# A graph-attention stage that stores its running sums, takes moments of two tiles at once and scatters its finished rows itself

**Trace summary.** The page is one execution under the profiler, slowest core; times in us unless marked ns, Lnnn a source line. Parts: engine busy times, 40 slices in busy tenths (PEclk is TensorE's granted clock), DMA queues, the critical chain, the costliest instruction groups (busy, mean ns, idle before and its releaser), DMA issues. The chain is left out here.

```text
span 4230.7 us, 89278 instructions
## 1 busy us (share of the span) xinstructions
PE 3230.3 (76%) x17532; PEld 2573.2 (61%) x17532; DVE 3073.6 (73%) x10677; ACT 2563.0 (61%) x6036; POOL 2387.4 (56%) x2527
## 2 busy tenths in 40 slices
PE   4899954554999999799999677667598858840787
PEld 2699952222788888677777555455388835530565
DVE  7888854444565665688888699999877788830998
ACT  0577742222566666688888587878777736630576
POOL 0255537776334434588888755555365436656465
PEclk9999975555999999899999888887799979975899
DMA  2588842232444444899999433333344347753343
GB/s 73 157 236 236 236 133 90 93 94 80 146 160 159 165 164 161 257 319 318 318 316 319 149 99 100 99 99 100 95 132 125 108 122 230 232 162 95 110 137 110
DMA packets 334415, 691.09 MB, mean 163 GB/s; under 512 B 69671, under 2 KB 179426, under 8 KB 334265
## 3 DMA queue, kind: packets, MB, share of 16 engines
q1 hardware_dynamic: 266697, 524.97, 39.4%
q0 software_dynamic: 67568, 164.67, 12.8%
HBM read 356.09 MB, written 344.69 MB: 166 GB/s over the span
## 5 line engine op out<-in xcount | busy, mean ns | idle before, releaser
L1131 POOL TENSOR_TENSOR mlp_r_parts<-mlp_r,mlp_r_parts 128x500 fp32r<-128x500 f32 x200 | 254.0, 1270 | 405.3 <-ACT mlp_r_parts L1117 396.9
L1270 PE MATMUL nodes_xp<-w_self,nodes_x3T 128*125 128x256 f32 x1600 | 415.4, 389 | 43.6 <-DVE nodes_elu L1371 42.3
L825 PE MATMUL gram<-gin_both,gin_am 125*128 125x257 f32 x404 | 204.2, 660 | 203.8 <-DVE gin_both L808 203.8
L1270 PEld LDWEIGHTS nodes_xp<-w_self,nodes_x3T 128*125 128x125 f32 x1600 | 268.8, 188 | 106.9 <-ACT nodes_x3T L1311 38.7
L1156 DVE BATCH_NORM_STATS2 mlp_stats<-mlp_y 128x500 f32 (+1 forms) x200 | 136.2, 681 | 253.0 <-ACT mlp_y L1107 253.0
L1070 PE MATMUL mlp_y<-mlp_hT,mlp_w 128*128 128x500 f32 x1200 | 296.5, 396 | 1.6 <-DVE mlp_hT L1150 0.8
L825 PEld LDWEIGHTS gram<-gin_both,gin_am 125*128 125x128 f32 x404 | 117.2, 320 | 290.8 <-issue 272.2
L1070 PE MATMUL mlp_y<-mlp_r_parts,mlp_w 128*128 128x500 f32 x1200 | 287.3, 388 | 0.8 <-ACT mlp_y L1107 0.8
L583 PE MATMUL gram<-rank_xc 125*128 125x257 f32 (+1 forms) x1600 | 279.1, 328 | 0.0
L184 POOL DMA_INDIRECT by_src<-rank_recs,rank_place x100 | 98.0, 980 | 311.5 <-DVE rank_recs L523 311.1
L583 PEld LDWEIGHTS gram<-rank_xc 125*128 125x128 f32 x1600 | 249.3, 191 | 22.4
(11 more groups left out here) (456 smaller groups left out, 11173.0 us busy)
## 6 DMA issues: line engine op xcount, KB each, us to landing
B<-mlp_y SPq DMA_DIRECT2D x100, 500.0 KB
nodes_y<-B SPq DMA_DIRECT2D x100, 500.0 KB
B<-nodes_u SPq DMA_DIRECT2D x100, 462.0 KB
rank_xin<-x SPq DMA_DIRECT2D x100, 448.0 KB
B<-rank_xc SPq DMA_DIRECT2D x100, 448.0 KB
mlp_h<-B SPq DMA_DIRECT2D x100, 448.0 KB
nodes_x<-x SPq DMA_DIRECT2D x100, 448.0 KB
out<-nodes_out SPq DMA_DIRECT2D x100, 448.0 KB
```

The costliest lines, as they stand in the source:

```text
L825: mm = pe.matmul(gram[:, m, 0:F + 1], am[:, s, 128 * m:128 * m + 128], both[:, s, 0:F + 1], start=False, stop=True, skip_group_check=True)
L1131: pool.tensor_tensor(rp[:, s, 1, m, :], r[:, s, m, :], rp[:, s, 0, m, :], ALU.subtract).then_inc(s_rp, 1)
L1270: pe.matmul(xp[:, b, j, :], x3T[:, s, k, P * j:P * j + P], w_self[:, k, 0:F], start=(k == 0), stop=False)
```

**Timings so far.**

| what | us |
|---|---|
| time, median of 3 runs | 4246.7 (4239.03 to 4248.12) |
| profiled execution, its own time | 4233.51 |
| span of the profiled execution | 4230.7 |
| TensorE busy | 3230.3 (76%) |
| VectorE busy | 3073.6 (73%) |
| ScalarE busy | 2563.0 (61%) |
| GpSimd busy | 2387.4 (56%) |
| `gat_edges`: VectorE's first and last running sum | 2409.4, 3024.2 |
| `gat_edges`: last finished row stored from | 3049.3 |

**Task.**

```python
# L1 (GAT), 4 heads of 64, over 12500 edges; n = nodes
h = x @ Wh
s = (h @ a1)[src] + (h @ a2)[dst]
e = exp(-leaky_relu(s, 0.2))
hp = segment_sum(e[:, None] * h[dst], src, n) / segment_sum(e, src, n)
out = elu(elu(hp))
# around it: x = norm(x + layer(x)), the next layers take x, and rows of the result go to out
# L2: attention over edges by dst, L3: GAT with self loops
```

**Change tried.**

`gat_edges` stores every `acc` to a scratch tensor and, once, gathers the row at each partition's last leading edge into `lead`; an index beyond the bound leaves a zero. The per-tile `keep_lead` is gone. Source scores are no longer clipped by two four-wide steps but read from PSUM in the addition. `bn_stats` reads two tiles at once, interleaved, and its mean and sum of squares are used directly, without aggregation; the steps behind it run once for a pair of tiles. The lags of the norm steps grow (ScalarE's last from 11 + 3 to 15 + 3). Finished rows are scattered to `out` by `gat_edges`, and `attention_sums` neither loads nor scatters them.

```diff
 # gat_edges, GpSimd
+            kept = Rows(ph, pool, T * P)
+            def put_out(at):
+                s = at.slot(RING)
+                pool.wait_ge(s_out, at.count(1, 1))
+                final.scatter(d["out"], meta["write"][:, at.col], out_all[:, s, :], s_wo[s])
...
+            def fetch_lead(at):
+                if not at.is_lead:
+                    return
+                pool.wait_ge(s_start, 1)
+                for k in range(RING):
+                    pool.wait_ge(s_ka[k], 32 * (T // RING))
+                kept.gather_within(lead_all[:, :], env["A"].rearrange("t p f -> (t p) f"), lead_ix[:, :], s_seen)
...
-            run_unrolled(pool, [(11, put_both), (0, fetch)], T + 1, LONG)
+            run_unrolled(pool, [(13, put_both), (18, put_out), (4, fetch_lead), (0, fetch)], T + 1, LONG)
 # SyncE: keep_out (out to G3) replaced by keep_acc (acc to A)
+                    sp.dma_start(env["A"][at.col, a:a + n, :].rearrange("o p f -> (o p) f"), acc[a:a + n, s, :]).then_inc(s_ka[s], 16)
 # TensorE
-            run_stages(pe, [(2, carry_over), (7, product), (6, turn_x3), (1, project), (0, turn_rows)], T + 1, **stages)
+            run_stages(pe, [(2, carry_over), (9, product), (8, turn_x3), (1, project), (0, turn_rows)], T + 1, **stages)
 # ScalarE: Ln and Exp of a pair of tiles in rsqrt2 and rsqrt3; norm2 and norm_out only apply them
-            run_stages(act, [(2 + AHEAD, weights), (3 + AHEAD, exps1), (8 + AHEAD, exps3), (3 + AHEAD, exps2),
-                             (6 + AHEAD, copy_x3), (5 + AHEAD, norm2), (AHEAD, copy_rows), (11 + AHEAD, norm_out)],
+            run_stages(act, [(2 + AHEAD, weights), (3 + AHEAD, exps1), (10 + AHEAD, exps3), (3 + AHEAD, exps2),
+                             (8 + AHEAD, copy_x3), (5 + AHEAD, rsqrt2), (7 + AHEAD, norm2), (AHEAD, copy_rows),
+                             (13 + AHEAD, rsqrt3), (15 + AHEAD, norm_out)],
                        T + 1, **stages)
 # VectorE
-                dve.tensor_scalar(low[:, s, n:HW], hp[:, b, n:HW], xs[:, l, F:F + 1], 0.0, ALU.mult, ALU.min).then_inc(s_low, 1)
...
-                dve.scalar_tensor_tensor(out=hg[:, s, n:HW], in0=hp[:, b, n:HW], scalar=xs[:, l, F:F + 1], in1=low[:, s, n:HW],
-                                         op0=ALU.mult, op1=ALU.max).then_inc(s_hs, 1)
...
-                dve.tensor_tensor(sc[:, s, 0, :], hg[:, s, F:F + H1], hg[:, s, F + H1:HW], ALU.add).then_inc(s_sc0, 1)
+                dve.scalar_tensor_tensor(out=sc[:, s, 0, :], in0=hp[:, at.slot(2), F + H1:HW], scalar=xs[:, at.slot(LONG), F:F + 1],
+                                         in1=hg[:, s, F:F + H1], op0=ALU.mult, op1=ALU.add).then_inc(s_sc0, 1)
...
+                wait(dve, s_ka[s], at.uses(RING, 32))
                 if at.is_lead:
-                    dve.wait_ge(s_lead, T)
+                    dve.wait_ge(s_seen, 16)
...
-            @edges_only
-            def keep_lead(at):
...
+            @pairs_only
+            def stats(at):
+                p = both(at)
+                dve.wait_ge(s_u, at.count(1, 1))
+                wait(dve, s_nm, at.uses(PAIR, 1, 1 - RING // PAIR))
+                dve.bn_stats(st[:, p, :].rearrange("p j n -> p (j n)"), u[:, p, :].rearrange("p j f -> p f j")).then_inc(s_st, 1)
 # variances, means, stats3, variances3, means3 are likewise done once for a pair
...
-            run_stages(dve, [(10, stats3), (8, keep_xp), (10, aggregate3), (2, keep_weights), (4, elus), (10, last3), (2, messages),
-                             (4, residual), (1, lows), (2, add), (4, stats), (1, projections), (2, denominators), (2, keep_lead),
-                             (9, elus3), (4, aggregate), (2, reciprocals), (1, scores), (9, residual3), (4, variances),
+            run_stages(dve, [(12, stats3), (10, keep_xp), (2, keep_weights), (4, elus), (6, means), (2, messages),
+                             (4, residual), (14, means3), (1, lows), (2, add), (4, stats), (1, projections), (2, denominators),
+                             (4, variances), (11, elus3), (2, reciprocals), (1, scores), (11, residual3), (12, variances3),
                              (2, quotients), (1, leaky), (2, minima)], T + 1, **stages)
 # attention_sums
-            run_stages(sp, [(14, keep), (4, load), (0, load_final)], T + 1, unroll=LONG, behind=LONG)
+            run_stages(sp, [(10, keep), (0, load)], T + 1, unroll=LONG, behind=LONG)
...
-            run_unrolled(pool, [(0, put_final), (10, put)], T + 1, LONG)
+            run_unrolled(pool, [(0, put)], T + 1, LONG)
```

More of the change, by code:

```diff
@@ L180, in gather, with gather_within @@
         self.pool.indirect_dma_start(out, None, table, bass.IndirectOffsetOnAxis(index, 0)).then_inc(sem, 16)
+    def gather_within(self, out, table, index, sem):
+        self.pool.indirect_dma_start(out, None, table, bass.IndirectOffsetOnAxis(index, 0),
+                                     bounds_check=self.bound, oob_is_err=False).then_inc(sem, 16)
     def scatter(self, table, index, rows, sem):
@@ L1444, in gat_edges @@
     sc = ph.sb("scores", [P, RING, 4, H1])
-    acc, lead = ph.sb("acc", [P, RING, F + H1]), ph.sb("lead", [P, F + H1])
+    acc, lead_all = ph.sb("acc", [P, RING, F + H1]), ph.sb("lead", [128, F + H1])
+    lead = rows_of(lead_all)
     den, rr = ph.sb("den", [P, RING, H1]), ph.sb("rr", [P, RING, H1])
@@ L1451, in gat_edges @@
     x3 = ph.sb("x3", [P, LONG, F])
-    st, mv, q, lnq, r, nm = (ph.sb(n, [P, RING, k]) for n, k in (("st", 6), ("mv", 2), ("q", 2), ("lnq", 2), ("r", 2), ("nm", 2)))
+    st, q, lnq, r, nm = (ph.sb(n, [P, RING, k]) for n, k in (("st", 3), ("q", 2), ("lnq", 2), ("r", 2), ("nm", 2)))
     x3T = ph.sb("x3T", [128, RING, KH, P])
-    ex, el, v, out = (ph.sb(n, [P, RING, F]) for n in ("ex", "el", "v", "out"))
-    neg, neg3 = ph.sb("neg", [P, RING, 1]), ph.sb("neg3", [P, RING, 1])
-    st3, mv3, q3, lnq3, r3, nm3 = (ph.sb(n, [P, RING, k]) for n, k in (("st3", 6), ("mv3", 2), ("q3", 1), ("lnq3", 1), ("r3", 1), ("nm3", 1)))
+    ex, el, v = (ph.sb(n, [P, k, F]) for n, k in (("ex", RING), ("el", RING), ("v", LONG)))
+    out_all = ph.sb("out", [128, RING, F])
+    out = rows_of(out_all)
+    st3, q3, lnq3, r3, nm3 = (ph.sb(n, [P, RING, k]) for n, k in (("st3", 3), ("q3", 1), ("lnq3", 1), ("r3", 1), ("nm3", 1)))
+    PAIR = 2
     tp, hp = ph.ps("tp", [128, 2, 4, 128]), ph.ps("hp", [P, 2, 512])
@@ L1459, in gat_edges, with both, both_long, pairs_only @@
     s_d, s_s, s_w2 = ([ph.sem(f"{n}{k}") for k in range(LONG)] for n in ("dst_rows", "src_rows", "both_stored"))
-    s_wo = [ph.sem(f"out_stored{k}") for k in range(RING)]
+    s_wo, s_ka = ([ph.sem(f"{n}{k}") for k in range(RING)] for n in ("out_stored", "acc_kept"))
+    s_r, s_nm, s_r3, s_nm3, s_place, s_seen, s_start, s_hold_p = (
+        ph.sem(n) for n in ("r", "nm", "r3", "nm3", "places", "lead_rows", "start", "hold_pool"))
+    place_i, place, place_e = ph.sb("place_i", [128, T], I32), ph.sb("place", [P, T]), ph.sb("place_end", [P, T])
+    seen, at_end, lead_ix = ph.sb("seen", [P, 1]), ph.sb("at_end", [P, 1]), ph.sb("lead_index", [128, 1], I32)
+    def both(at):
+        return slice(at.slot(RING) - at.slot(PAIR), at.slot(RING) - at.slot(PAIR) + 2)
+    def both_long(at):
+        return slice(at.slot(LONG) - at.slot(PAIR), at.slot(LONG) - at.slot(PAIR) + 2)
+    def pairs_only(step):
+        return lambda at: step(at) if at.slot(PAIR) == 1 or at.is_lead else None
     names = ("transposed", "xT", "projected", "low", "h", "score", "leaky", "weights", "weights_kept", "messages",
@@ L1467, in gat_edges @@
     stages, AHEAD = dict(unroll=LONG, behind=LONG), 3
-    s_blank, s_hs = ph.sem("blank"), ph.sem("src_scores")
+    s_blank = ph.sem("blank")
     (fresh_d, fresh_s), s_index = (ph.sb(n, [128, T + 1], I32) for n in ("u_of_dst", "u_of_src")), ph.sem("index")
@@ L1473, in _ @@
         def _(pool):
-            single, double = Rows(ph, pool, 3 * N), Rows(ph, pool, 3 * N // 2)
+            single, double, final = Rows(ph, pool, 3 * N), Rows(ph, pool, 3 * N // 2), Rows(ph, pool, N)
             pool.tensor_scalar(fresh_d[:, 0:T], meta["other"][:, :], 2 * N, None, ALU.add).then_inc(s_index, 1)
             pool.tensor_scalar(fresh_s[:, :], meta["node"][:, :], 2 * N, None, ALU.add).then_inc(s_index, 1)
+            pool.iota(place_i[:, :], [[P, T]], base=0, channel_multiplier=1).then_inc(s_place, 1)
             pool.wait_ge(s_index, 2)
+            kept = Rows(ph, pool, T * P)
             def fetch(at):
@@ L1491, in put_both, with keep_acc @@
                 double.scatter(env["pairs"], meta["write"][:, at.col], both_all[:, l, :], s_w2[l])
-            run_unrolled(pool, [(11, put_both), (0, fetch)], T + 1, LONG)
+            def fetch_lead(at):
[6 more added lines that the diff above has]
+            run_unrolled(pool, [(13, put_both), (18, put_out), (4, fetch_lead), (0, fetch)], T + 1, LONG)
             for l in range(LONG):
                 pool.wait_ge(s_w2[l], 16 * -(-(T + 1 - l) // LONG))
+            for s in range(RING):
```

(128 more changed lines are left out.)

**Predicted.** The prediction took VectorE to bound the GAT stage: 97 us saved there less 12 us charged leaves 85, plus 25 us in the attention stage, 110 us in all, giving 4137 us, range 4095 to 4190.

**Effect.** Change in run time: -2.8%.

The changed kernel takes 4127.69 us (4126.6 to 4129.95, 4 runs) against 4246.37 us: ratio 0.9724, 95% interval 0.9708 to 0.9741, 118.7 us less. Its profiled execution has a span of 4125.8 us, 104.9 less than before; in that pair of traces the GAT stage (`gat_edges`) begins about 11 us later, by stages that the change doesn't touch, so from there on the trace gains 116.2 us.

A forecast was written before the change was run, and what follows sets the result against it.

The forecast's parts named there:

- VectorE's term: GAT stage: fewer and shorter VectorE steps save about 0.97 us per tile, 97 us over 101 tiles, all on the path.
- GpSimd's added scatter: GAT stage: one more scatter, 1.03 us per tile, fits narrowly in GpSimd's idle 2.45 us per tile; nothing charged.
- the forecast's way to a slower kernel: GAT stage: scatters ahead of gathers delay rows; about 6.5 us per tile, attention gains nothing, 4285 us; chance slower 0.05.
- Lead tile and longer orders: GAT stage: lead tile waits for a store and a gather, and orders are longer; 12 us charged, leaving 85.
- The attention stage gives 25 us: Attention stage: less traffic returns two thirds of VectorE's 37.9 us idle before the residual, 25 us.
- the next limit: Attention stage: TensorE, busy 79.60 of 100 us, limits next after VectorE, busy 84.35.

**Why the prediction was right, and where three of its terms were not.**

The forecast was 4137 us, 110 us less; 118.7 us came. The main cause is VectorE's work in the GAT stage (`gat_edges`, timed from the first to the last running sum), which VectorE bounds: with the new list of steps, and the finished rows still sent as before, the stage took 497.1 us instead of 610.3, 113.2 us less. Moving the finished rows to GpSimd's list then took 29.0 us of it back, so 84.2 us remain, and gave 48.8 us in the attention stage (`attention_sums`), where SyncE had two DMA starts per tile less. Direction and place were right. That the total is near is in part luck, for the errors of the terms cancel: VectorE's term came out 16 us better than forecast and the attention stage's 24, against 29 for GpSimd, which was put at nothing, and 7 for the lead tile.

- **VectorE bounds the GAT stage, and about 0.97 us per tile goes, 97 us in all: right in the work, and without the pauses.** The stage as a whole (stretch, length, busy of TensorE, its weight loads, VectorE, ScalarE and GpSimd, clock, DMA share, GB/s), in the kernel before, in the changed kernel with the finished rows sent as before, and in the changed kernel with the leading runs kept tile by tile as before:

```profile
2409.40:3019.70 610.30, 432.68 (x1841) 311.28 (x1840) 581.40 (x2713) 489.33 (x1426) 307.11 (x284) 0.81 0.31 97
2418.00:2915.10 497.10, 359.25 (x1828) 264.07 (x1826) 489.85 (x1882) 380.25 (x1040) 307.78 (x282) 0.94 0.49 143
2415.20:2970.10 554.90, 401.91 (x1828) 304.84 (x1826) 527.57 (x1981) 381.16 (x1040) 384.60 (x368) 0.82 0.32 103
```

VectorE's pauses in the same three stretches, in which no engine holds it (us, times, longest):

```profile
DVE gat_st L988 <- issue: 25.7, 8, 3.3
DVE gat_x_xp L1867 <- issue: 3.1, 8, 0.4
DVE gat_x_xp L1856 <- issue: 24.9, 8, 3.2
```

Of the 113.2 us, 91.6 are less work, a little under the 97 forecast, and 21.7 are time that VectorE no longer stands still, nearly all of it in pauses that come once every eight tiles; the forecast had no term for these, and they, not the work, made the stage gain 16 us more than forecast. With the leading runs put back the stage took 554.9 us. So not keeping them per tile is worth 57.8 us of the 113.2, 37.7 of it work, or 0.38 us per tile, where the forecast charged 0.40 from start to start for a step of 0.48 us duration. The moments of two tiles and the shorter scores are worth the other 55.4; no run separates these two. One reading was off without harm to the sum: a tile had 28 instructions on VectorE, not 27, as the aggregation ran twice per tile. The stretch from 2700 to 2900 us thus went at 6.4 us per tile; the mean of the stage, 610.3 us over 99 tiles, is the 6.2 that was forecast.

- **GpSimd's added scatter fits, narrowly, in its idle 2.45 us per tile: this step failed.** Only the 1.03 us of the transfer was charged. Each indirect transfer is followed by 0.30 us before the next can begin, and the mean of one rose to about 1.09 us: four take 5.56 us per tile, above the 5.1 us that VectorE needs in the same stretch with the finished rows sent as before (5.02 in the mean of the stage). GpSimd then waits for nobody. It cost 29.0 us in the steady part (526.1 us, and 497.1 with the finished rows sent as before). That it was the transfer's time and not the order of the scatter ahead of the gathers, the forecast's way to a slower kernel, is read from GpSimd's waits: it waited for ScalarE's results less than 1 us in 400. GpSimd's gathers in the kernel before, 2500 to 2900 us:

```profile
L180 POOL DMA_INDIRECT gat_xs<-B,gat_u_of_src x63 | 78.8, 1250 | 19.2 <-issue 19.2
L180 POOL DMA_INDIRECT gat_xd<-B,gat_u_of_dst x63 | 62.3, 989 | 22.1 <-issue 18.6 <-DVE gat_hg L1653 3.5
```

The sum that should have been made is all transfers with their pauses, the two gathers, the scatter of 1.03 us and the added one of the same length: (1.25 + 0.99 + 1.03 + 1.03 + 4 x 0.30) = 5.5 us, against the 5.2 us that the forecast itself left VectorE, 6.2 less 0.97.

- **Lead tile and longer orders, 12 us: too small.** They cost 19.3 us: 2.8 more until the lead tile's sum (VectorE stands 3.2 us for the gathered rows) and 16.5 more behind it. With the finished rows sent as before they cost 8.5 us (5.2 and 3.3), so 12 would have been enough without GpSimd's scatters of finished rows; what the term lacked is that these are still under way at the stage's end, where GpSimd starts one every 1.29 us:

```profile
2985.70 0.98 POOL L189 DMA_INDIRECT out<-gat_out,write  x1 [0.30 <-issue]
2986.99 0.98 POOL L189 DMA_INDIRECT out<-gat_out,write  x1 [0.30 <-issue]
```

- **The attention stage gives 25 us, as less traffic lets kept rows arrive: right that it gains, wrong in mechanism and half in size.** It gave 48.8 us. The wait for `att_xd` that the profile puts down to a DMA was a wait for its start: SyncE issued six starts per tile, two for each of a store and two loads, back to back in 3.10 us, and that was the tile's time, 3.07 us. Adding two starts per tile of a sixteenth of the bytes to the changed kernel took the stage from 255.3 to 293.9 us; loading the same bytes with five starts instead of six in the kernel before took it from 304.1 to 276.1 us, at a higher data rate (258 against 233 GB/s). About 10 us of the 48.8 are not explained by the starts alone; the bytes may have a part in them, and no run separates that. Freed of it, VectorE is the limit, busy 99.08 of 100 us, and TensorE, which the forecast had as the next limit, is busy 97.14. Nearly all the idle time of VectorE came back, not two thirds of it.

The Trainium skill, page "DMA: Bandwidth & Descriptors", section "Issuing engines are not separate DMA queues", says that spreading DMAs over issuing engines only saves the sequencer's time to initiate them, which is usually small beside the DMA. In this case that time was not small: initiating six DMAs, 3.10 us, was the whole time of a tile. No run here spread starts over several engines.

The move of the finished rows by itself is worth little. With it alone undone in the changed kernel, the attention stage took 49.4 us more (304.7 against 255.3), the GAT stage 29.0 less, the lead tile's sum came 2.4 later and the next stage 13.2 sooner behind it: a net gain of about 10 us by the move in the traces. By the times it is at the edge of what the runs can tell: the ratios to the kernel before, 0.9724 and 0.9749, have intervals that overlap (0.9708 to 0.9741, 0.9733 to 0.9765). Most of the outcome is VectorE's shorter list of steps and the pauses that went with it.

**What to carry to other kernels.**

Before work is moved to an engine that looks idle, add up its whole list with the pauses between its instructions, and compare it with the pace that the bottleneck will have after the change, not the one it has now. A wait for a DMA may be a wait for its start: look at the issuing queue's own timeline and whether it ever waits; if it doesn't, fewer and larger starts help where fewer bytes do little. Here five starts instead of six for the same bytes took the kernel before 24.5 us down.

**What the runs showed of the hardware that was not expected.**

- A start on SyncE of 64 bytes a row costs almost as much as one of 1 KB a row: 0.77 against 0.82 us for a pair of starts over 112 and 13 rows. Added to each tile of the changed kernel, such a pair made its attention stage 38.6 us longer.
- VectorE's gaps of 3.2 us once every eight tiles, which is once in each turn of its loop, all but vanish with a shorter list of steps: 22.5 us in 400 before, 24.9 with the leading runs put back, 3.0 in the changed kernel, 3.1 in it with the finished rows sent as before. The instruction queue moved 42 packets in that stretch before, 47 with the leading runs put back, 10 in the changed kernel, and 12 with the finished rows sent as before, so the likely cause is that the shorter loop no longer has to be loaded again; no run changed the loop's length alone. The Trainium skill, page "Runtime: NRT & Kernel Launch", section "Instruction fetch mechanics", describes such a stall at a taken branch whose target is no longer held; the packets and the gaps agree with it.
